# Self-attention loop of a two-layer decoder block: three accumulator banks for the context halves, and the transposing transfer of the probabilities in two parts

**Profile.** How to read it: one execution, slowest core, us unless ns; L and a number is a source line. 1 busy time by engine, 2 the same in 40 slices (tenths; PEclk the granted TensorE clock), 3 DMA queues, 4 the chain that set the end, 5 groups by cost and what they waited for, 6 DMA issues and landing times.

```text
span 781.3 us, 14029 instructions
## 1 busy us (share of the span) xinstructions
PE 712.8 (91%) x4191; PEld 580.7 (74%) x4191; DVE 594.4 (76%) x1531; ACT 478.0 (61%) x995; POOL 332.1 (43%) x322
## 2 busy tenths in 40 slices
PE   5888988888888859899999999999999999999895
PEld 2355866666666647688888888888888888888784
DVE  4778666777777637778878879789788788798866
ACT  2852347888888743677576666666665665756610
POOL 0165985565555443353344155234324342522323
PEclk9889998999999979999999999999999999999998
DMA  8720303444444551030110111011101101030101
GB/s 307 275 109 5 130 12 71 86 95 84 94 85 93 125 122 54 0 109 1 55 55 2 54 54 52 2 54 54 33 21 54 54 0 54 0 107 0 43 2 54
DMA packets 73042, 51.92 MB, mean 66 GB/s; under 512 B 52976, under 2 KB 57584, under 8 KB 73008
## 3 DMA queue, kind: packets, MB, share of 16 engines
q1 hardware_dynamic: 73008, 51.50, 23.5%
HBM read 37.86 MB, written 1.05 MB: 50 GB/s over the span
## 4 chain that ended last, share of the span: by engine, by line
PE 55%; DVE 15%; DMA 8%; ACT 8%; issue 7%; POOL 5%; SPq 1%; DVEq 0%; ACTq 0%; POOLq 0%
PE bank L1682 15%; PE bank L1684 14%; PE bank L1683 14%; PE bank L2021 7%; DMA ptb<-phl 7%; DVE ptl L1507 2%; DVE phl L1347 2%; DMA ctxn<-in_ctx 2%; DVE px L1492 1%; ACT wqh L825 1%; POOL wkl L502 1%; ACT px L961 1%; DVE rowp L1381 1%; POOL wvl L507 1%; PE bank L1989 1%
## 5 line engine op out<-in xcount | busy, mean ns | idle before, releaser
L961 ACT ACTIVATE px<-px,small 128x512 f32<-128x512 f32 x128 | 91.5, 716 | 121.3 <-DVE small L1492 121.3
L611 POOL TENSOR_TENSOR wol<-stg,woh 128x512 fp32r<-128x512 f32 x32 | 40.5, 1299 | 113.6 <-ACT woh L921 113.6
L1507 DVE TENSOR_TENSOR ptl<-bank,pth 128x512 fp32r<-128x512 f32 x128 | 82.1, 682 | 6.0 <-ACT pth L967 4.9
L626 POOL TENSOR_TENSOR small<-small,half 128x4 f32<-128x4 f32 x32 | 36.1, 1129 | 116.2 <-DVE small L1470 116.2
L1492 DVE CUSTOM_DVE_ANT_0 px<-bank,mk 128x512 f32<-128x512 f32 x128 | 82.7, 681 | 1.5 <-PE bank L1684 1.5
L1682 PE MATMUL bank<-ptl,vh 128*128 128x256 f32 x256 | 75.2, 294 | 5.6 <-DVE ptl L1507 3.7
L1684 PE MATMUL bank<-pth,vh 128*128 128x256 f32 x256 | 72.7, 284 | 0.0
L1683 PE MATMUL bank<-pth,vl 128*128 128x256 f32 x256 | 72.6, 284 | 0.0
L2021 PE MATMUL bank<-cst,px 128*128 128x128 f32 x512 | 70.2, 277 | 1.3 <-DVE px L1501 1.1
L967 ACT ACTIVATE pth<-bank 128x512 fp32r<-128x512 f32 x128 | 69.6, 597 | 1.4 <-PE bank L2021 0.5
L1501 DVE TENSOR_SCALAR px<-px,small 128x512 f32<-128x512 f32 x128 | 62.3, 487 | 4.5
(11 more groups left out here) (248 smaller groups left out, 2102.1 us busy)
## 6 DMA issues: line engine op xcount, KB each, us to landing
stg<-in_wqT SPq DMA_DIRECT2D x8, 1024.0 KB, 5.5
stg<-in_woT SPq DMA_DIRECT2D x8, 1024.0 KB, 5.3
waraw<-in_waT SPq DMA_DIRECT2D x1, 3072.0 KB, 15.6
ctxn<-in_ctx SPq DMA_DIRECT2D x2, 1024.0 KB, 13.7
ctr<-in_ctxT SPq DMA_DIRECT2D x8, 256.0 KB, 2.9
wkraw<-in_wkT SPq DMA_DIRECT2D x1, 2048.0 KB, 7.7
wvraw<-in_wvT SPq DMA_DIRECT2D x1, 2048.0 KB, 7.8
m<-in_m0T SPq DMA_DIRECT2D x2, 512.0 KB, 3.8
```

The costliest lines, as they stand in the source:

```text
L961: act.activation(px[k][:], px[k][:], ACT.Exp, scale=-1.0, bias=xmx[:, k:k + 1], accum_out=xz[:, k:k + 1]).then_inc(s_exp, 1)
L1507: dve.tensor_tensor(ptl[:, :, cols], bank[2 + q][:].rearrange("p (k q) -> p k q", q=P), pth[:, :, cols].bitcast(F32), ALU.subtract).then_i ...
```

**Timings so far.**

| | before |
|---|---|
| time, median of 3 (lowest to highest) | 786.42 us (784.4 to 788.03) |
| profiled execution, its own time | 783.05 us |
| profiled execution, span of its records | 781.3 us |
| mean granted TensorE clock | 0.972 |
| busy: TensorE matmul | 712.8 us (91%) |
| busy: VectorE | 594.4 us (76%) |
| busy: ScalarE | 478.0 us (61%) |
| busy: GpSimd | 332.1 us (43%) |
| chain that ended last: TensorE | 55% |
| chain that ended last: DMA `ptb<-phl` | 7% |

**Computes.**

```python
def reference(x, ctx, ...):
    ...
    # sublayer 4: self-attention
    qkv = hidden_states @ w_attn + b_attn                       # (2, 256, 1536)
    scores = einsum('bqhd,bkhd->bhqk', q, k) / HEAD_DIM         # 32 heads of 16
    scores = where(causal, scores + slopes * (k_pos - q_pos), -inf)
    out = einsum('bhqk,bkhd->bqhd', softmax(scores), v).reshape(B, S, HIDDEN)
    x = layernorm(x + out @ w_proj + b_proj)
    # sublayer 5: cross-attention; these two products depend on ctx alone
    k = rmsnorm((ctx @ k_proj_w.T) as (B, 8, 512, 128), k_norm_w)
    v = (ctx @ v_proj_w.T) as (B, 8, 512, 128)
    ...
```

**Modification.** The context halves take three banks in turn, 6, 7 and 3: halves 0 to 3 lie in banks 6, 7, 3, 6 in an even round and in 7, 3, 6, 7 in an odd one. The waits ahead of each half follow the bank's last user, so half 2 of an even round waits for the second key half of the round before, and half 3 for the first key half of its own round. The transposing DMA of a unit becomes two, each of 384 of the 768 columns: the high part's is issued when ScalarE has written it, the low part's, after it on the same queue, when VectorE has written that. Each part has semaphores of its own: `high_part` waits for the high part's transfer of two units earlier, `two_parts` for the low part's, and `probs_values` for both.

```diff
-        d_pt = [sem(f"d_pt{n}") for n in range(2)]
+        d_ph = [sem(f"d_ph{n}") for n in range(2)]
+        d_pl = [sem(f"d_pl{n}") for n in range(2)]
...
+        CTX_BANK = ((6, 7, 3, 6), (7, 3, 6, 7))
...
             def transpose_probs(i, u):
-                sp.wait_ge(phl_ready, i * 8 + u + 1)
+                sp.wait_ge(ph_high, i * 8 + u + 1)
+                sp.sem_inc(sp_passed, 1)
                 if not (isinstance(i, int) and i * 8 + u < 2):
-                    sp.sem_inc(sp_passed, 1)
                     sp.wait_ge(pv_done, i * 8 + (u - 1))
                     sp.sem_inc(sp_passed, 1)
-                sp.dma_start_transpose(ptb[:, u % 2, :].rearrange("p (a q) -> p a q", q=P),
-                                       phl[:, u % 2].rearrange("p a k -> p (a k)")).then_inc(d_pt[u % 2], 16)
+                for part, done in enumerate((d_ph, d_pl)):
+                    if part:
+                        sp.wait_ge(phl_ready, i * 8 + u + 1)
+                        sp.sem_inc(sp_passed, 1)
+                    sp.dma_start_transpose(ptb[:, u % 2, part * KQ:(part + 1) * KQ].rearrange("p (a q) -> p a q", q=P),
+                                           phl[:, u % 2, part, :]).then_inc(done[u % 2], 16)
...
                 def high_part(u):
...
-                        act.wait_ge(d_pt[u % 2], 16 * (i * 4 + u // 2))
+                        act.wait_ge(d_ph[u % 2], 16 * (i * 4 + u // 2))
...
                 def key_square(h):
-                    act.activation(yb[:, 1, :], bank[6 + h][:], ACT.Square).then_inc(k_square, 1)
+                    act.activation(yb[:, 1, :], bank[CTX_BANK[odd][h]][:], ACT.Square).then_inc(k_square, 1)
...
             def two_parts(i, u):
...
-                    dve.wait_ge(d_pt[u % 2], 16 * (i * 4 + u // 2))
+                    dve.wait_ge(d_pl[u % 2], 16 * (i * 4 + u // 2))
...
             def probs_values(i, u):
-                pe.wait_ge(d_pt[u % 2], 16 * (i * 4 + (u // 2 + 1)))
+                pe.wait_ge(d_ph[u % 2], 16 * (i * 4 + (u // 2 + 1)))
+                pe.wait_ge(d_pl[u % 2], 16 * (i * 4 + (u // 2 + 1)))
...
                 def context_half(n, cs):
...
-                        if n >= 2:
-                            if first and n == 2:
-                                pe.wait_ge(wv_split, C)
-                            pe.wait_ge(k_row, i * 2 + h + 1)
-                        elif not first:
-                            pe.wait_ge(v_out, i * 2 - 1 + h)
+                        if first and n == 2:
+                            pe.wait_ge(wv_split, C)
+                        if not first and n == odd:
+                            pe.wait_ge(v_out, i * 2 - 1)
+                        if not first and n == 1 + odd:
+                            pe.wait_ge(v_out, i * 2)
+                        if n == 2 and not odd and not first:
+                            pe.wait_ge(k_row, i * 2)
+                        if n == 0 and odd:
+                            pe.wait_ge(k_row, i * 2)
+                        if n == 3:
+                            pe.wait_ge(k_row, i * 2 + 1)
                     for c in cs:
                         cols = slice(h * D, (h + 1) * D)
-                        ins = product(bank[6 + h][:], cth[odd][:, c, :], ctl[odd][:, c, :], wh[:, c, cols],
+                        ins = product(bank[CTX_BANK[odd][n]][:], cth[odd][:, c, :], ctl[odd][:, c, :], wh[:, c, cols],
                                       wl[:, c, cols], c == 0, c == C - 1)
```

More of the change, by code:

```diff
@@ L863, in values_out @@
                         act.wait_ge(sc_done, 8 * CT)
-                    act.activation(vf[:, bass.ds(i, 1), h * D:(h + 1) * D], bank[6 + h][:].unsqueeze(1), ACT.Copy)\
+                    act.activation(vf[:, bass.ds(i, 1), h * D:(h + 1) * D],
+                                   bank[CTX_BANK[odd][2 + h]][:].unsqueeze(1), ACT.Copy)\
                         .then_inc(v_out, 1)
@@ L1368, in rows_out, with dve_body @@
                                   ALU.mult).then_inc(o_out, 1)
-            def dve_body(i, first=False):
+            def dve_body(i, odd, first=False):
                 def maxima(u):
@@ L1399, in key_rows @@
                     dve.tensor_tensor(yb[:, 0, :].rearrange("p (g d) -> p g d", d=HD),
-                                      bank[6 + h][:].rearrange("p (g d) -> p g d", d=HD),
+                                      bank[CTX_BANK[odd][h]][:].rearrange("p (g d) -> p g d", d=HD),
                                       kpw[:, 4 * h:4 * h + 4].unsqueeze(2).broadcast_to([P, 4, HD]), ALU.mult)\
@@ L1419, in dve_body @@
                         rows_out(i - 1, 1)
-            dve_body(0, first=True)
+            dve_body(0, 0, first=True)
             with dve.Fori(0, CT // 2 - 1) as j:
-                dve_body(j * 2 + 1)
-                dve_body(j * 2 + 2)
-            dve_body(CT - 1)
+                dve_body(j * 2 + 1, 1)
+                dve_body(j * 2 + 2, 0)
+            dve_body(CT - 1, 1)
             two_parts(CT - 1, 7)
```

**After the run.** Change in run time: +1.9%.

The changed kernel takes 802.03 us (median of 4 runs, 800.91 to 804.26) against 786.62 us before (4 runs): a ratio of 1.0193, 95% interval 1.0153 to 1.0233. It is slower by 15.4 us. The profiled execution took 802.05 us, the one before 783.05 us; its mean granted TensorE clock is 0.971 against 0.972, so the clock doesn't explain the difference.

The account below looks back on a forecast made before the run. TensorE bounds the loop, ScalarE just behind: 20.5 us a round less 2.1 gives a floor of about 18.4; expecting 19.2 saves 1.3 us in about seven rounds, 9 to 10 us in all, hence 777 us, range 767 to 791.

Parts of the forecast that it names:

- what the second transfer costs the queue: SyncE's queue, per round: nothing added if time goes by blocks; 3 to 5 us with a fixed part of a third to a half.
- the idle queue time: Queue waits 38.4 of 102 us for the low part, so is occupied about 12.7 us of a 20.5 us round.
- the likely case: Added queue time still fits the round; kernel faster by over 0.5%, chance 0.73, 777 us predicted.
- The rival: On the queue, three blocks hold as long as six: 22.4 us a round, about 800 us; 0.16 for slower by over 0.5%.
- the rest beside the transposes: Queue time per round for everything but transposing transfers, taken as 3.0 of about 12.7 us.
- The gain expected of the banks: In the loop, with the split's help: 1.3 us off in about seven rounds, some 9 to 10 us in all.
- TensorE's wait for the key row: Ahead of the value halves, 2.1 us a round (10.5 us in five rounds); the third bank takes it away.
- ScalarE is just behind: In the loop, ScalarE is busy 17.3 us a round and waits 1.8 us for the transposing transfer's slot.
- let the split relieve it: ScalarE's slot wait eases: the high part's transfer starts before VectorE finishes the low part and is half as long.

**Why the prediction was wrong.**

**The main cause.** The changed kernel is slower because a transposing transfer holds SyncE's queue (the sequencer that issues it) for nearly the same time at all three sizes measured: 1.212 us for six blocks of 128 columns, 1.188 us for three, 1.107 us for one. Two per unit instead of one, for eight units, fill the queue: 16 x 1.188 + 3.85 us for the context load and the gaps = 22.85 us a round, where the round took 20.41 us before. In the traces the loop of eight rounds takes 191.9 us in place of 172.1. Shown both ways: with one transfer per unit put back and the three banks kept, the kernel took 782.54 us (ratio to before 0.9952); with the two transfers alone, without the banks, 807.3 us (1.0254). And it is the queue, not the later landing of the low part nor the doubled semaphores: the kernel before, with one more one-block transposing transfer per unit that no other engine waits for, took 805.68 us (1.0233), while its unit's own transfer landed after 2.8 us in place of 2.7. The same block as a plain copy, which holds the queue for 0.465 us, with the same semaphores and bytes, took 792.43 us (1.0065). Nor is it the clock: its mean is 0.971, and 0.972 before.

**The sum's step that failed: what the second transfer costs the queue.** The prediction took half or more of the 1.21 us to go by size, with a fixed part of a third to a half, so that 3 to 5 us a round of the idle queue time would be used. Halving the transfer took off 0.024 us of 1.212: the half holds the queue for 98% of the whole's time. Two halves cost 2 x 1.188 - 1.212 = 1.164 us more a unit, 9.3 us a round, and twice as many gaps come on top; the prediction's own figures left 20.5 - 12.7 = 7.8 us a round idle. The trace of before had only one size of transposing transfer, so it bore no number for the split of this cost; the likely case was built on an assumed one.

**The rival was the outcome.** The prediction gave 16% to the case that a transfer of three blocks holds the queue as long as one of six, with 22.4 us a round and about 800 us. Measured were 22.85 us a round and 802.03 us. The mechanism was named and priced, and the missing 0.45 us a round lie in the rest beside the transposes: 3.85 us where 3.0 us were taken, less 0.35 us because a half holds the queue for 1.188 us and not 1.21. The sum had kept that rest at its size of before, though the gaps between issues double with the issues.

**The gain expected of the banks was also too large.** The prediction took 1.3 us off a round, 9 to 10 us in all. TensorE's wait for the key row did go (10.5 us to nothing in five rounds). With the banks alone, 11.5 us of waits for ScalarE's copies out of bank 0 took its place, ScalarE's own wait for the transfer stayed (9.0 us before, 9.5 us after), and three steady rounds took 20.52 us each against 20.41 us. The prediction had said that ScalarE is just behind, but had let the split relieve it. The run's median for the banks alone is 3.2 us under before, but the loops in the traces take 171.8 and 172.1 us, and those of the two kernels with split transfers 191.9 with three banks and 192.7 with two. So by one execution of each the banks are worth under 1 us in the loop. The medians of these last two kernels differ by 5.3 us and their profiled executions by 6.1; 4.4 us of that stand ahead of the loop, with a granted clock of 0.95 against 0.83 from 40 to 80 us. Where the 3.2 us lie stays open. The prediction counted most of TensorE's removed wait as time won, while the chain that ended last went mostly elsewhere in the loop: before the change the transfer `ptb<-phl` had 30.9% of it from 165 to 262 us, its largest share.

**Right:** that TensorE's wait goes with the third bank (with the two transfers and only two banks it was 1.2 us too, so in the changed kernel the full queue would have hidden it in any case), and that a half-size transfer lands sooner once issued (2.3 us from issue to landing, 2.7 us before). Those 0.4 us are worth nothing when the issue itself comes late: ScalarE's wait for the high part's transfer grew from 9.0 to 25.9 us in the same 102 us.

**A queue with room left isn't free either.** The prediction took any added queue time that still fits into the round as costing nothing, and I held the same for the runs behind it. The table gives the share of 102 us in the loop (160 to 262 us) in which the queue waited for nobody, the ratio to the kernel before, and the length of the loop in the one profiled execution of each kernel.

| kernel | queue occupied | ratio | loop, us |
|---|---|---|---|
| before | 60% | 1 | 172.1 |
| three banks, one transfer | 60% | 0.9952 | 171.8 |
| before, and a plain copy per unit | 85% | 1.0065 | 180.6 |
| three banks, split in every second unit | 85% | 1.0038 | 174.5 |
| three banks, split (the change) | 100% | 1.0193 | 191.9 |
| two banks, split | 100% | 1.0254 | 192.7 |
| before, and a small transposing transfer per unit | 99% | 1.0233 | 196.0 |

The plain copy cost 5.7 us in the median and 8.5 us in its loop. The split in every second unit cost 6.5 us in the median over the banks alone, but only 2.7 us in the loop, and its ratio's interval (0.9993 to 1.0082) includes 1. So a queue occupied for 85% can cost time, shown by the copy, but the occupied share doesn't say how much. That unevenly spaced units then find the queue held is how I read it; that wasn't isolated.

The Trainium skill, page "DMA: Bandwidth & Descriptors", section "Issuing engines are not separate DMA queues", says that the sequencer's time to initiate a DMA "is usually small relative to the DMA itself". The measurement here decides otherwise for transposing transfers: 1.188 us on the sequencer of 2.3 us from the start of the issue to the landing, about half. So it isn't a cost to leave out of a sum.

**What to carry to other kernels.**

Before splitting a transfer, add up the issuing queue as you would an engine: number of issues times the time one holds the sequencer, plus a gap for each. Here one issue of a transposing transfer is 1.1 to 1.2 us at any size tried, so splitting to start earlier costs a whole issue for 0.4 us of landing time; fewer, larger transfers are the direction. When a wait is removed from the busiest engine, look first at whether the engine just behind it (here ScalarE, with 17.3 of 20.5 us busy) still sets when the next buffer comes free.

**What the runs showed of the hardware.**

- The sequencer's time for one issue: transposing, 1.107 us for one block of 128 columns (16-bit elements, 128 partitions), 1.188 us for three, 1.212 us for six (1.234 us beside the one-block transfers); a plain copy of one such block 0.465 us, the context load of 256 KB 0.38 us.
- From the start of the issue to the landing: transposing 2.2 us for one block, 2.3 us for three, 2.7 us for six (2.8 us beside the one-block transfers); the plain copy 1.7 us. Queued behind one another, 16 transposing transfers of three blocks a round left the DMA engines busy for only 0.37 to 0.39 of the time.
